# Input layer in 64-row halves with its bank copies shared out, in a fused convolution and spectral-gating kernel

## The chip, the cores and the metric

One NeuronCore of a Trainium2 chip runs the whole program. The metric is the device time of one execution in microseconds; the profile page gives the span from the first to the last instruction, a little shorter.

## The reference, cut to what matters

The input is x of 16 images, 32 channels, 96 x 96 pixels, f32.

```python
x = x + conv9x9(gn(x), gaussian_taps) + bias              # L0, 32 -> 32 channels
y = conv1x1(gn(x), w_in) + b_in                           # 32 -> 64 channels: "the input layer"
f = rfft2(8x8 patches of y) * fft1
y = irfft2(complex(gelu(f.real), gelu(f.imag)) * fft2)
x = x + conv1x1(gelu(depthwise7x7(y) + b_dw), w_out) + b_out
```

gn is a group normalisation over 16 groups.

## The kernel before, in words

The program is software-pipelined over images. Pass `it` runs the 9x9 convolution of image `it`, the spectral part of image `it - 1` and the output layer of image `it - 2`, and prepares the first parts of image `it + 1`. There are 18 passes. Each is unrolled into 40 steps, and every engine has its own hand-ordered list of work per step; nothing but semaphores ties the lists together, so work waits behind whatever its engine was given earlier.

The convolution is done as 12 parts of 27 matmuls (`conv_part`, L870; 288 columns, f32r). `CONV_TO` spreads the 324 matmuls over the steps by `CONV_WEIGHT`. When part a is finished (`FINISH[a]`), VectorE adds its product into `x1` (`add_product`, L700 to L717; the sixth part of each half-image is followed by three batch-norm statistics). Five parts ahead, the input of a later part is prepared: `normalise` (VectorE, L661), `lean` (VectorE, L675), `mix_inner` (GpSimd, L395), `transform` (VectorE L685 or GpSimd L408), `split_high` (ScalarE, L471) and `split_low` (GpSimd, L417), the last three at step `SPLIT[a]`.

The early steps 0 to 8 hold the output layer, one unit a step: TensorE turns (`turn`, L883), ScalarE copies (L478), TensorE projects (`project`, L893), VectorE adds (`add_out`, L798). ScalarE normalises the input `xbn` at steps 6 to 8 (L514).

The input layer runs at steps 9 to 17, one unit a step: two f32 matmuls over all 128 rows (L968; the image lies in four bands of 32 channels over the partitions, so `win` is block-diagonal with 256 columns), into one of the four PSUM banks that `two_ps` and `inv_ps` lend. VectorE adds the bias row and writes the patch layout (L757). An f32 matmul appears as two records.

The spectral part takes 16 groups m of four channels. `forward` (L910) is at step 18 + m, `scale_spectrum` (VectorE, L727), `gelu_spectrum` (ScalarE, L501) and `weigh` (GpSimd, L424) follow, `inverse` (L923) is at step 20 + m, `to_z` (VectorE, L739) and `odd_to_z` (ScalarE, L487) copy out, SyncE moves the sides by DMA (L354), and `depthwise` (L941) with `gelu_pixels` (ScalarE, L494) is at step 24 + m. From step 20 on the steps go in pairs: at an even n TensorE does the convolution share, `forward(n)`, both inverses, both depthwise steps, `forward(n+1)`, and at n + 1 only convolution. VectorE's order for a pair is: what is finished or prepared at n, then scale(n), to_z(n), to_z(n+1), scale(n+1). The first `forward` of a pass waits for all of the patches.

Of the kernel before, what the change touches and what calls it, by code (L numbers as in the profile page):

```python
# [70 lines left out]
STEPS = 40  # L71
WIN_STEP, DFT_STEP, IDFT_STEP, DW_STEP = 9, 18, 20, 24
XBN_STEP = 6
# [40 lines left out]
def build(nc, x, l0_weight, l0_bias, w_in, b_in, fft1, fft2, dw_taps, b_dw, w_out, b_out,  # L114
          c_dft, c_idft, c_ident, c_group, c_grid, out):
    ctx = ExitStack()
    with ctx:
# [16 lines left out]
        dw = sb("dw", [P, C2, 2, PX])  # L134
        win = sb("win", [P, C2, BANDS])
        bin_row = sb("bin_row", [P, C2])
# [58 lines left out]
        xbn_ready = sem("xbn_ready")  # L195
        win_done, win_ready = sem("win_done"), sem("win_ready")
        dft_done, idft_done = sem("dft_done"), sem("idft_done")
# [6 lines left out]
        stored = sem("stored")  # L204
        NWIN = BR * PAIRS // 2
        X1_ADDS = CHUNKS * ADDS[-1]
# [16 lines left out]

        def win_units(n):

            return range(n - WIN_STEP, n - WIN_STEP + 1) if 0 <= n - WIN_STEP < NWIN else range(0)

# [21 lines left out]

        def new_chunks(it, n, conv, prep):  # L250

            return [(i, t // PARTS) for a in range(ACCS) if conv and FINISH[a] == n for i, t in target(it, a, prep) if t % PARTS == 0]

# [125 lines left out]
        def _(pool):  # L379
# [52 lines left out]
            def one_pass(it, conv, prep, spectral):  # L432
                last = it - 1
                for n in range(STEPS):
                    if spectral and n == GN2_STEP + 4:
                        inverse_std(gn2, veps2, rstd2, last)
                    if prep and n == STATS_STEP + 7:
                        inverse_std(gn1, veps1, rstd1, it + 1)
                    for i, s in new_chunks(it, n - 2, conv, prep):
# [20 lines left out]
        def _(act):  # L460
# [42 lines left out]
            def one_pass(it, parity, seen, conv, prep, spectral, output):  # L503
                last = it - 1
                for n in range(STEPS):
# [3 lines left out]
                    if spectral and 0 <= r < BR:  # L509

                        if r == 0:
                            act.wait_ge(norm2, it)
                            act.wait_ge(relayed[1 - parity], RELAYS * seen)
                        nc.scalar.activation(xbn[:, r].rearrange("p c (y x) -> p y c x", y=PATCH),  # L514
                                             xb[:, 1 - parity, PATCH * r:PATCH * (r + 1), :].rearrange("p y (c x) -> p y c x", c=PC),
                                             ACT.Identity, bias=gn2[:, 7:8], scale=gn2[:, 6:7]).then_inc(xbn_ready, 1)
                    steps = taken(n, conv) if spectral else ()
                    if len(steps) < 2:
# [26 lines left out]
            for q in range(BANDS):  # L545
                nc.scalar.activation(win[C * q:C * q + C, :, q], win_in[C * q:C * q + C, :], ACT.Copy).then_inc(win_laid, 1)
            one_pass(0, 0, 0, True, True, False, False)
# [10 lines left out]
        def _(dve):  # L558
# [118 lines left out]
            def transform(i, a):  # L677
# [7 lines left out]
                v.scalar_tensor_tensor(xt[:, a % 2, :, :], left, scale, right, ALU.mult, ALU.add).then_inc(xt_dve, 1)  # L685

            def add_product(it, parity, a, half):

# [52 lines left out]
            def one_pass(it, parity, seen, conv, prep, spectral, output):  # L741
# [3 lines left out]
                for n in range(STEPS):  # L745
# [6 lines left out]
                    if spectral and n == GN2_STEP + 4:  # L752
                        group_norm(gn2, last, rstd2, norm2)
                    for w in (win_units(n) if spectral else ()):

                        dve.wait_ge(win_done, NWIN * last + w + 1)
                        v.tensor_tensor(patches[:, :, :].rearrange("p o (q t) -> p o q t", q=BANDS)[:, :, :, 2 * w:2 * w + 2],  # L757
                                        win_ps[w % 4][:, :].rearrange("p (t o q) -> p o q t", t=2, o=C2),
                                        bin_row[:, :].unsqueeze(2).unsqueeze(3).broadcast_to([P, C2, BANDS, 2]), ALU.add).then_inc(win_ready, 1)
                    steps = taken(n, conv) if spectral else ()  # L760
# [18 lines left out]
                    for i, s in new_chunks(it, n - 1, conv, prep):  # L779
                        lean(i, s)  # L780
# [4 lines left out]
                    for i, s in new_chunks(it, n, conv, prep):  # L785
                        normalise(i, parity if i is it else 1 - parity, s)
                    if len(steps) == 2:
# [58 lines left out]
        def _(pe):  # L846
# [99 lines left out]
            def one_pass(it, first, conv, prep, spectral, output):  # L946
                last = it - 1
                for n in range(STEPS):
# [7 lines left out]
                    if output and 1 <= n <= UNITS:  # L956
                        project(it - 2, n - 1)
                    for w in (win_units(n) if spectral else ()):

                        r = 2 * w // PAIRS  # L960
                        pe.wait_ge(xbn_ready, BR * last + r + 1)
                        if w >= 4:
                            pe.wait_ge(win_ready, NWIN * last + w - 3)
                        if w == 2 and output:
                            pe.wait_ge(out_ready, UNITS * last)
                        for t in (2 * w, 2 * w + 1):
                            j = t % PAIRS
                            done = mm(win_ps[w % 4][:, BANDS * C2 * (t % 2):BANDS * C2 * (t % 2 + 1)],  # L968
                                      xbn[:, r, 2 * j:2 * j + 2, :].rearrange("p a n -> p (a n)"),
                                      win[:, :, :].rearrange("p o q -> p (o q)"), start=True, stop=True)  # L970
                        done.then_inc(win_done, 1)
                    if steps:
# [110 lines left out]
```

## Time and profile before

| | us |
|---|---|
| median of 3 runs | 1812.28 (1811.53 to 1813.46) |
| the profiled execution, its own time | 1815.23 |
| its span in the trace | 1812.7 |

The mean granted TensorE clock is 0.99. A timeline row reads: start, length, engine, line, operation, tiles, shapes, count, and in brackets the engine's idle time before it and what ended that. A matmul's length includes the pipeline behind it, so a row's start against the next row's start tells the pace, not the length.

### The profile page before, as it was taken

Reading aid. Unit: us, or ns where it says so; the run is one execution under the profiler, and the core shown is the slowest. Engines: PE = TensorE matmul, PEld = TensorE weight load, DVE = VectorE, ACT = ScalarE, POOL = GpSimd, SP = SyncE. Lnnn points to the kernel's source line nnn. Section 1 sums busy time; section 2 is a strip of 40 time slices with the busy share of each in tenths; the row PEclk is TensorE's granted clock in tenths of the full one; section 3 lists DMA queues with packets and bytes.
Section 4 is the critical chain, followed back from the end, with each engine's and each line's share of the span. In section 5 each row is a group of like instructions: output and inputs, shape, how many; then the busy total and the mean of one; then the engine's idle time right before and its main releaser. Section 6 shows DMA issues by size and latency. Waiting matters only on the chain.

```text
span 1812.7 us, 39586 instructions
## 1 busy us (share of the span) xinstructions
PE 1673.6 (92%) x14208; PEld 1449.2 (80%) x14208; DVE 1200.1 (66%) x2833; ACT 847.8 (47%) x1954; POOL 619.4 (34%) x683
## 2 busy tenths in 40 slices
PE   0499999999999999999999999999999999999986
PEld 0498888888888888888889788888978888888855
DVE  8848577584866758476684857668485765848472
ACT  1314536364353635535363544626354462645554
POOL 2334334142432414344242433424243342424130
PEclk9999999999999999999999999999999999999988
DMA  7121233323223332322334232233423333322232
GB/s 134 23 53 44 67 66 80 77 67 72 65 65 69 83 77 68 73 62 64 66 86 80 62 72 59 73 67 80 86 57 71 64 75 66 78 59 59 57 77 62
DMA packets 219803, 125.29 MB, mean 69 GB/s; under 512 B 118744, under 2 KB 217432, under 8 KB 217432
## 3 DMA queue, kind: packets, MB, share of 16 engines
q1 hardware_dynamic: 219608, 122.76, 31.1%
q8 instruction: 114, 1.87, 0.5%
q14 instruction: 81, 0.66, 0.1%
HBM read 23.59 MB, written 18.87 MB: 23 GB/s over the span
## 4 chain that ended last, share of the span: by engine, by line
PE 32%; issue 29%; POOL 18%; DVE 12%; ACT 4%; SPq 2%; DMA 2%; POOLq 1%; DVEq 0%; ACTq 0%
PE conv_ps L870 12%; POOL yg L424 11%; PE inv_ps L893 6%; PE dw_ps L941 4%; POOL x_lo L417 3%; PE two_ps L883 3%; DVE patches L757 3%; DVE st L649 2%; SPq L354 2%; PE two_ps L968 2%; ACT z L487 2%; DMA zside<-z 2%; PE inv_ps L968 1%; PE two_ps L910 1%; POOL xt L408 1%
## 5 line engine op out<-in xcount | busy, mean ns | idle before, releaser
L870 PE MATMUL conv_ps<-x_hi,taps_lo 128*128 128x288 f32 x1728 | 566.2, 328 | 0.0
L870 PE MATMUL conv_ps<-x_hi,taps_hi 128*128 128x288 f32 x1728 | 528.6, 306 | 23.0 <-DVE taps_lo L828 21.1
L870 PE MATMUL conv_ps<-x_lo,taps_hi 128*128 128x288 f32 x1728 | 529.0, 306 | 0.0
L424 POOL TENSOR_TENSOR yg<-yg,fft_col 80x576 f32<-80x576 f32 x256 | 292.6, 1143 | 487.7 <-ACT yg L501 487.7
L739 DVE COPY z<-inv_ps 64x288 f32<-64x288 f32 (+2 forms) x768 | 332.4, 433 | 58.5 <-PE inv_ps L923 38.8
L870 PEld LDWEIGHTS conv_ps<-x_hi,taps_hi 128*128 128x128 f32 x1728 | 327.8, 190 | 45.1 <-DVE taps_lo L828 21.2
L870 PEld LDWEIGHTS conv_ps<-x_lo,taps_hi 128*128 128x128 f32 x1728 | 327.8, 190 | 32.2 <-issue 31.4
L870 PEld LDWEIGHTS conv_ps<-x_hi,taps_lo 128*128 128x128 f32 x1728 | 327.4, 189 | 24.9 <-issue 19.1
L501 ACT ACTIVATE yg<-yg 80x576 f32<-80x576 f32 x256 | 175.2, 684 | 299.8 <-DVE yg L727 299.7
L487 ACT ACTIVATE z<-inv_ps 64x288 f32<-64x288 f32 (+2 forms) x768 | 302.0, 393 | 23.1 <-PE inv_ps L923 4.4
L417 POOL TENSOR_TENSOR x_lo<-xt,x_hi 128x288 fp32r<-128x288 f32 x192 | 153.4, 799 | 375.2 <-ACT x_hi L471 375.2
L727 DVE TENSOR_TENSOR yg<-two_ps,fft_col 80x288 f32<-80x288 f32 x512 | 209.1, 448 | 92.6 <-PE two_ps L910 90.0
L471 ACT ACTIVATE x_hi<-xt 128x288 fp32r<-128x288 f32 x192 | 84.7, 442 | 379.7 <-POOL xt L408 268.4
L941 PE MATMUL dw_ps<-z,dw 128*64 128x144 f32 x2048 | 218.9, 289 | 19.3 <-DMA zside<-z 10.9
L941 PE MATMUL dw_ps<-zside,dw 96*64 96x144 f32 x2048 | 217.4, 287 | 0.0
L910 PE MATMUL two_ps<-patches,dft 64*80 64x288 f32 x1024 | 184.3, 437 | 26.0 <-DVE patches L757 21.2
L494 ACT ACTIVATE pix<-dw_ps,bdw_col 128x144 f32<-128x144 f32 x512 | 156.9, 380 | 67.8 <-PE dw_ps L941 65.3
L923 PEld LDWEIGHTS inv_ps<-yg,idft 80*64 80x64 f32 x2048 | 118.0, 137 | 71.4 <-issue 36.0
L923 PE MATMUL inv_ps<-yg,idft 80*64 80x144 f32 x2048 | 163.9, 296 | 7.7 <-POOL yg L424 7.1
L798 DVE SCALAR_TENSOR_TENSOR xb<-inv_ps,bout_col,xb 128x256 f32<-128x256 f32 x144 | 69.7, 484 | 140.9 <-PE inv_ps L893 139.0
L941 PEld LDWEIGHTS dw_ps<-z,dw 128*64 128x64 f32 x2048 | 137.3, 137 | 27.4 <-DMA zside<-z 14.6
L893 PE MATMUL inv_ps<-yg,wout 128*128 128x256 f32 x576 | 150.7, 385 | 3.3 <-ACT yg L478 3.3
(107 smaller groups left out, 1752.7 us busy)
## 6 DMA issues: line engine op xcount, KB each, us to landing
zside<-z SPq DMA_DIRECT2D x768, 78.0 KB, 2.8
x<-in_x_dram SPq DMA_DIRECT2D x64, 288.0 KB, 5.9
xb<-x SPq DMA_DIRECT2D x256, 72.0 KB, 2.1
out_dram<-xb SPq DMA_DIRECT2D x64, 288.0 KB, 4.4
dw<-in_dw_taps_dram SPq DMA_DIRECT2D x4, 1024.0 KB, 15.2
wout<-in_w_out_dram SPq DMA_DIRECT2D x8, 4.0 KB, 2.0
zside<-in_c_grid_dram SPq DMA_DIRECT2D x1, 121.5 KB, 2.1
xb<-in_l_weight_dram SPq DMA_DIRECT2D x4, 12.0 KB, 1.7
```

The costliest lines, as they stand in the source:

```text
L417: pool.tensor_tensor(x_lo[:, a % PARTS, :, PAD9:PAD9 + W], xt[:, a % 2, :, :], x_hi[:, a % PARTS, :, PAD9:PAD9 + W].bitcast(F32), ALU.subt ...
L424: pool.tensor_tensor(spectrum[0:NFR, m % YRING], spectrum[0:NFR, m % YRING], fft2_col[0:NFR, GC * m:GC * (m + 1)].unsqueeze(2).broadcast_t ...
L487: nc.scalar.activation(to, pixels, ACT.Copy).then_inc(z_odd, 1)
L494: nc.scalar.activation(pix[:, 2 * m + a, :], dw_ps[m % 2][:, NPATCH * a:NPATCH * (a + 1)], ACT.Gelu, bias=bdw_col[:, 2 * m + a:2 * m + a + ...
L501: nc.scalar.activation(spectrum[0:NFR, m % YRING], spectrum[0:NFR, m % YRING], ACT.Gelu).then_inc(gelu1, 1)
L727: v.tensor_tensor(spectrum[0:NFR, m % YRING].rearrange("f c (n p) -> f p c n", p=2)[:, p], two_ps[p][0:NFR, 0:GC * NPOS].rearrange("f (c n ...
L739: v.tensor_copy(to, pixels).then_inc(z_even, 1)
L870: done = mm(conv_ps[a % CONV_BANKS][:, 0:CN], taps[:, j, dx, :], data[:, j, :, dx:dx + W], start=(i == 0), stop=(i == MACS - 1))
L893: done = mm(inv_ps[u % 2][:, 0:UQ * PX], wout[:, c].rearrange("p q o -> p (q o)"), turned[:, u % 2, :, PX * c:PX * (c + 1)].rearrange("p e ...
L910: done = mm(two_ps[p][0:NFR, 0:GC * NPOS], dft[PX * p:PX * (p + 1), 0:NFR], data, start=True, stop=True)
L923: done = mm(inv_ps[m % 2][PX * c:PX * (c + 1), NPATCH * a:NPATCH * (a + 1)], idft[0:NFR, :], spectrum[0:NFR, m % YRING, 2 * a + c, :], sta ...
L941: done = mm(dw_ps[m % 2][PX * c:PX * (c + 1), NPATCH * a:NPATCH * (a + 1)], dw[0:rows, ch, side, :], data.rearrange("p (r c) -> p r c", c= ...
```

## The change: what it does, and the diff

- The input layer's 18 matmuls a pass (128 rows, 256 columns) become 36 (64 rows, 128 columns), issued alternately for rows 0 to 63 and 64 to 127, each half into a PSUM bank of its own. They stand in three bursts ("trips") of 12, at steps 10, 13 and 16, instead of nine units at steps 9 to 17. A trip fills four banks with 384 columns each, and the next trip waits until all four are emptied.
- Of the 12 bank copies of a pass, VectorE does eight with the bias as before. In trips 0 and 1, banks 1 and 3 are copied by ScalarE without bias, and GpSimd then adds the bias row in place in SBUF.
- `CONV_WEIGHT` is changed: steps 1 to 17 hold 81 convolution matmuls instead of 49, step 0 holds 17 instead of 20, and steps 18 to 39 hold 226 instead of 255. So the parts finish at other steps.
- From step 20 on, preparations are put at the odd step of a pair (`settled`), behind both spectra of the pair, and VectorE's `transforms` there come after `add_product`.

| part a | 0 | 1 | 2 | 3 | 4 | 5 | 6 | 7 | 8 | 9 | 10 | 11 |
|---|---|---|---|---|---|---|---|---|---|---|---|---|
| finished at step, before | 3 | 12 | 18 | 20 | 22 | 24 | 27 | 30 | 32 | 35 | 37 | 39 |
| finished at step, after | 3 | 9 | 14 | 18 | 20 | 22 | 25 | 28 | 31 | 34 | 37 | 39 |
| `SPLIT`, before | 4 | 15 | 19 | 21 | 23 | 25 | 28 | 33 | 33 | 36 | 38 | 39 |
| `SPLIT`, after | 4 | 12 | 15 | 19 | 21 | 23 | 27 | 31 | 33 | 35 | 39 | 39 |

```diff
-WIN_STEP, DFT_STEP, IDFT_STEP, DW_STEP = 9, 18, 20, 24
+WIN_TRIPS = (10, 13, 16)
+WIN_POS = PAIRS // 2
+DFT_STEP, IDFT_STEP, DW_STEP = 18, 20, 24
-CONV_WEIGHT = [20 if n == 0 else 3 if n < DFT_STEP else 16 if n < IDFT_STEP else 14 if n < DW_STEP
+CONV_WEIGHT = [20 if n == 0 else 5 if n < 10 else 6 if n < DFT_STEP else 16 if n < IDFT_STEP else 14 if n < DW_STEP
...
+def settled(n):
+    return n if n < IDFT_STEP else n | 1
+NORMAL = {a: settled(FINISH[a]) for a in range(ACCS) if (a + AHEAD) % PARTS == 0}
+LEAN = {a: settled(FINISH[a] + 1) for a in NORMAL}
+MIX = {a: settled(LEAN[a] + 1) for a in NORMAL}
-    SPLIT.append(min(STEPS - 1, max([FINISH[_a] + (1 if (_a + AHEAD) % PARTS else 3), *SPLIT[-1:]])))
+    SPLIT.append(min(STEPS - 1, max([settled(FINISH[_a] + (3 if _a in NORMAL else 1)), *SPLIT[-1:]])))
...
+        LENT = [(r, bank) for r in range(len(WIN_TRIPS) - 1) for bank in (1, 3)]
...
 # GpSimd, after the step's preparations
+                    for r in (win_trips(n) if spectral else ()):
+                        for k, (t, bank) in enumerate(LENT):
+                            if t == r:
+                                pool.wait_ge(win_copied, len(LENT) * last + k + 1)
+                                to, _ = win_bank(r, bank)
+                                pool.tensor_tensor(to, to, win_bias(), ALU.add).then_inc(win_biased, 1)
 # ScalarE, ahead of the step's split_high
+                        for bank in (b for t, b in LENT if t == r):
+                            act.wait_ge(win_done, NWIN * last + 4 * r + bank + 1)
+                            nc.scalar.activation(to, product, ACT.Copy).then_inc(win_copied, 1)
 # VectorE
-                    for i, a in ahead(it, n, conv, prep):
-                        if a % PARTS >= POOL_PARTS:
-                            transform(i, a)
+                    if n < IDFT_STEP:
+                        transforms(it, n, conv, prep)
...
                     for a in (finished(n) if conv else ()):
                         add_product(it, parity, a, 0)
...
+                    if n >= IDFT_STEP:
+                        transforms(it, n, conv, prep)
 # TensorE: the first forward
-                        pe.wait_ge(win_ready, NWIN * (last + 1))
+                        pe.wait_ge(win_ready, DVE_BANKS[-1] * (last + 1))
+                        pe.wait_ge(win_biased, len(LENT) * (last + 1))
 # TensorE: the input layer
+                        if r:
+                            pe.wait_ge(win_ready, DVE_BANKS[-1] * last + DVE_BANKS[r])
+                            pe.wait_ge(win_copied, len(LENT) * last + 4 * r - DVE_BANKS[r])
+                        for third in range(2):
+                            for t in range(WIN_POS):
+                                for h in range(2):
+                                    rows = slice(PX * h, PX * (h + 1))
+                                    done = mm(win_ps[2 * third + h][:, P * t:P * (t + 1)],
+                                              xbn[rows, r, 2 * j:2 * j + 2, :].rearrange("p a n -> p (a n)"),
+                                              win[rows].rearrange("p o q -> p (o q)"), start=True, stop=True)
```

## Rows read from the trace of the kernel before

**Rows 1.** The page's head: span, then busy time, share and instructions of TensorE.

```profile
span 1812.7 us, 39586 instructions
PE 1673.6 (92%) x14208; PEld 1449.2 (80%) x14208; DVE 1200.1 (66%) x2833; ACT 847.8 (47%) x1954; POOL 619.4 (34%) x683
```

**Rows 2.** Waits of the whole run: who waited for whom, us, times, longest.

```profile
PE two_ps L910 <- DVE patches L757: 21.2, 15, 1.5
```

**Rows 3.** Timeline of TensorE: the last depthwise pair of two successive passes.

```profile
856.46 0.47 PE L941 MATMUL dw_ps<-z,dw 128*64 128x144 f32 x4 [0.40 <-DMA zside<-z]
...
963.27 0.47 PE L941 MATMUL dw_ps<-z,dw 128*64 128x144 f32 x4 [0.33 <-DMA zside<-z]
```

**Rows 4.** Timeline of TensorE: first two of nine input-layer units, three convolution matmuls between.

```profile
879.24 1.03 PE L968 MATMUL two_ps<-win,zside 128*128 128x256 f32 x4
...
880.51 1.02 PE L968 MATMUL two_ps<-win,zside 128*128 128x256 f32 x4
```

**Rows 5.** Timeline of TensorE: 15 successive convolution matmuls (first and last), a forward transform, convolution.

```profile
894.23 0.29 PE L870 MATMUL conv_ps<-x_hi,taps_hi 128*128 128x288 f32 x1
...
896.12 0.29 PE L870 MATMUL conv_ps<-x_hi,taps_lo 128*128 128x288 f32 x1
896.34 0.72 PE L910 MATMUL two_ps<-patches,dft 64*80 64x288 f32 x4
896.99 0.40 PE L870 MATMUL conv_ps<-x_hi,taps_hi 128*128 128x288 f32 x1
897.23 0.30 PE L870 MATMUL conv_ps<-x_lo,taps_hi 128*128 128x288 f32 x1
```

**Rows 6.** Timeline cut to 896.35 to 896.40 us: weight loads in flight.

```profile
896.34 0.15 PEld L910 LDWEIGHTS two_ps<-patches,dft 64*80 64x80 f32 x2 [0.17 <-issue]
```

**Rows 7.** Groups by line and shape, whole run: busy us, mean ns, idle before.

```profile
L424 POOL TENSOR_TENSOR yg<-yg,fft_col 80x576 f32<-80x576 f32 x256 | 292.6, 1143 | 487.7 <-ACT yg L501 487.7
L708 DVE SCALAR_TENSOR_TENSOR x<-conv_ps,x 128x288 f32<-128x288 f32 x256 | 100.3, 449 | 54.8 <-PE conv_ps L870 54.8
L478 ACT ACTIVATE yg<-two_ps 128x512 f32<-128x512 f32 x144 | 84.1, 594 | 127.0 <-PE two_ps L883 127.0
L757 DVE TENSOR_TENSOR patches<-two_ps,bin_row 128x512 f32<-128x512 f32 x80 | 54.9, 686 | 19.4 <-PE two_ps L968 19.4
L395 POOL TENSOR_TENSOR mix<-xn 128x288 f32<-128x288 f32 x32 | 26.1, 815 | 207.4 <-DVE xn L661 203.7 <-DVE xn L665 3.8
```

**Rows 8.** Windows: length, busy by engine, from the first unit to the first forward.

```profile
879.24:893.34 14.10, 12.64 (x73) 11.46 (x71) 12.18 (x25) 0.44 (x1) 3.15 (x4) 1.00 0.36 85
```

**Rows 9.** Timeline of TensorE: the output layer's projection in step 6.

```profile
873.53 1.13 PE L893 MATMUL inv_ps<-yg,wout 128*128 128x256 f32 x4 [0.18 <-ACT yg L478]
```

**Rows 10.** Timeline: the pair at step 22 (TensorE, then VectorE, then GpSimd) and the next inverses.

```profile
906.85 0.71 PE L910 MATMUL two_ps<-patches,dft 64*80 64x288 f32 x4
908.63 0.71 PE L910 MATMUL two_ps<-patches,dft 64*80 64x288 f32 x4
913.23 0.47 PE L923 MATMUL inv_ps<-yg,idft 80*64 80x144 f32 x4
...
907.62 0.82 DVE L727 TENSOR_TENSOR yg<-two_ps,fft_col 80x288 f32<-80x288 f32 x2 [0.73 <-PE two_ps L910]
...
912.76 1.14 POOL L424 TENSOR_TENSOR yg<-yg,fft_col 80x576 f32<-80x576 f32 x1 [2.38 <-ACT yg L501]
```

**Rows 11.** Timeline of VectorE: the sixth part of a half-image is added, with its statistics.

```profile
860.61 0.46 DVE L713 TENSOR_TENSOR x<-x,conv_ps 128x288 f32<-128x288 f32 x1 [5.28 <-PE conv_ps L870]
861.10 1.48 DVE L717 BATCH_NORM_STATS2 st<-x 128x6 f32<-128x384 f32 x3
```

**Rows 12.** Timeline, steps 32 to 36: gelu of spectrum 32, then second inverse of pair 34, first depthwise of pair 36.

```profile
944.38 0.68 ACT L501 ACTIVATE yg<-yg 80x576 f32<-80x576 f32 x1 [2.59 <-DVE yg L727]
...
950.62 0.71 PE L923 MATMUL inv_ps<-yg,idft 80*64 80x144 f32 x8 [0.45 <-POOL yg L424]
...
957.41 0.47 PE L941 MATMUL dw_ps<-z,dw 128*64 128x144 f32 x4 [0.63 <-ACT pix L494]
```

More of the change, by code:

```diff
@@ L134, in build @@
         dw = sb("dw", [P, C2, 2, PX])
-        win = sb("win", [P, C2, BANDS])
+        win = sb("win", [P, C2, 2])
         bin_row = sb("bin_row", [P, C2])
@@ L195, in build @@
         xbn_ready = sem("xbn_ready")
-        win_done, win_ready = sem("win_done"), sem("win_ready")
+        win_done, win_ready, win_copied, win_biased = sem("win_done"), sem("win_ready"), sem("win_copied"), sem("win_biased")
         dft_done, idft_done = sem("dft_done"), sem("idft_done")
@@ L204, in build @@
         stored = sem("stored")
-        NWIN = BR * PAIRS // 2
+        NWIN = 4 * len(WIN_TRIPS)
+        LENT = [(r, bank) for r in range(len(WIN_TRIPS) - 1) for bank in (1, 3)]
+        DVE_BANKS = [4 * r - sum(t < r for t, _ in LENT) for r in range(len(WIN_TRIPS) + 1)]
         X1_ADDS = CHUNKS * ADDS[-1]
@@ L222, in wait_xt, with win_bank, win_bias, win_trips @@
                 engine.wait_ge(xt_dve, DVE_PARTS * (CHUNKS * i + s) + j - POOL_PARTS + 1)
-        def win_units(n):
-            return range(n - WIN_STEP, n - WIN_STEP + 1) if 0 <= n - WIN_STEP < NWIN else range(0)
+        def win_bank(r, bank):
+            third, h = divmod(bank, 2)
+            at = PAIRS * r + WIN_POS * third
+            return (patches[:, :, :].rearrange("p o (q t) -> p o q t", q=BANDS)[:, :, 2 * h:2 * h + 2, at:at + WIN_POS],
+                    win_ps[bank][:, 0:P * WIN_POS].rearrange("p (t o q) -> p o q t", t=WIN_POS, o=C2))
+        def win_bias():
+            return bin_row[:, :].unsqueeze(2).unsqueeze(3).broadcast_to([P, C2, 2, WIN_POS])
+        def win_trips(n):
+            return [r for r, step in enumerate(WIN_TRIPS) if step == n]
         def halo_parts(m, c):
@@ L248, in ahead, with new_chunks @@
             return [t for a in range(ACCS) if conv and SPLIT[a] == n for t in target(it, a, prep)]
-        def new_chunks(it, n, conv, prep):
-            return [(i, t // PARTS) for a in range(ACCS) if conv and FINISH[a] == n for i, t in target(it, a, prep) if t % PARTS == 0]
+        def new_chunks(steps, it, n, conv, prep):
+            return [(i, t // PARTS) for a in steps if conv and steps[a] == n for i, t in target(it, a, prep)]
         block = ctx.enter_context(nc.Block())
@@ L438, in one_pass @@
                         inverse_std(gn1, veps1, rstd1, it + 1)
-                    for i, s in new_chunks(it, n - 2, conv, prep):
+                    for i, s in new_chunks(MIX, it, n, conv, prep):
                         mix_inner(i, s)
@@ L516, in one_pass @@
                                              ACT.Identity, bias=gn2[:, 7:8], scale=gn2[:, 6:7]).then_inc(xbn_ready, 1)
+                    for r in (win_trips(n) if spectral else ()):
+                        for bank in (b for t, b in LENT if t == r):
+                            act.wait_ge(win_done, NWIN * last + 4 * r + bank + 1)
+                            to, product = win_bank(r, bank)
+                            nc.scalar.activation(to, product, ACT.Copy).then_inc(win_copied, 1)
                     steps = taken(n, conv) if spectral else ()
@@ L545, in _ @@
             for q in range(BANDS):
-                nc.scalar.activation(win[C * q:C * q + C, :, q], win_in[C * q:C * q + C, :], ACT.Copy).then_inc(win_laid, 1)
+                nc.scalar.activation(win[C * q:C * q + C, :, q % 2], win_in[C * q:C * q + C, :], ACT.Copy).then_inc(win_laid, 1)
             one_pass(0, 0, 0, True, True, False, False)
@@ L685, in transform, with transforms @@
                 v.scalar_tensor_tensor(xt[:, a % 2, :, :], left, scale, right, ALU.mult, ALU.add).then_inc(xt_dve, 1)
+            def transforms(it, n, conv, prep):
+                for i, a in ahead(it, n, conv, prep):
+                    if a % PARTS >= POOL_PARTS:
+                        transform(i, a)
             def add_product(it, parity, a, half):
@@ L753, in one_pass @@
                         group_norm(gn2, last, rstd2, norm2)
[L754 to L759, printed above, removed]
+                    for r in (win_trips(n) if spectral else ()):
+                        for bank in range(4):
+                            if (r, bank) not in LENT:
+                                dve.wait_ge(win_done, NWIN * last + 4 * r + bank + 1)
+                                to, product = win_bank(r, bank)
+                                v.tensor_tensor(to, product, win_bias(), ALU.add).then_inc(win_ready, 1)
                     steps = taken(n, conv) if spectral else ()
@@ L775, in one_pass @@
                         add_product(it, parity, a, 1)
-                    for i, a in ahead(it, n, conv, prep):
-                        if a % PARTS >= POOL_PARTS:
-                            transform(i, a)
-                    for i, s in new_chunks(it, n - 1, conv, prep):
-                        lean(i, s)
+                    if n < IDFT_STEP:
+                        transforms(it, n, conv, prep)
+                        for i, s in new_chunks(LEAN, it, n, conv, prep):
+                            lean(i, s)
                     for a in (finished(n) if conv else ()):
@@ L784, in one_pass @@
                             add_product(it, parity, a, 1)
-                    for i, s in new_chunks(it, n, conv, prep):
+                    if n >= IDFT_STEP:
+                        transforms(it, n, conv, prep)
+                    for i, s in new_chunks(NORMAL, it, n, conv, prep):
                         normalise(i, parity if i is it else 1 - parity, s)
+                    if n >= IDFT_STEP:
+                        for i, s in new_chunks(LEAN, it, n, conv, prep):
+                            lean(i, s)
                     if len(steps) == 2:
@@ L957, in one_pass @@
                         project(it - 2, n - 1)
-                    for w in (win_units(n) if spectral else ()):
-                        r = 2 * w // PAIRS
+                    for r in (win_trips(n) if spectral else ()):
                         pe.wait_ge(xbn_ready, BR * last + r + 1)
-                        if w >= 4:
-                            pe.wait_ge(win_ready, NWIN * last + w - 3)
-                        if w == 2 and output:
+                        if r:
+                            pe.wait_ge(win_ready, DVE_BANKS[-1] * last + DVE_BANKS[r])
+                            pe.wait_ge(win_copied, len(LENT) * last + 4 * r - DVE_BANKS[r])
+                        elif output:
                             pe.wait_ge(out_ready, UNITS * last)
[L966 to L971, printed above, removed]
+                        for third in range(2):
+                            for t in range(WIN_POS):
+                                j = WIN_POS * third + t
+                                for h in range(2):
[3 more added lines that the diff above has]
+                                              win[rows].rearrange("p o q -> p (o q)"), start=True, stop=True)
+                                    if t == WIN_POS - 1:
+                                        done.then_inc(win_done, 1)
                     if steps:
```

## The prediction

> **What bounds the kernel now.** I read the page's head first: TensorE is busy for 92% of the span, the others for 34 to 66% [rows 1]. A busy TensorE is not one at its peak, so I went on to the pace in its timeline and to who waits for whom. One pass takes 106.8 us from one last depthwise pair to the next [rows 3], and inside it TensorE moves almost without a pause. The pauses are few and have names: the first forward transform waits for VectorE's patches, 15 times, 1.4 us each [rows 2]; a projection waits for ScalarE [rows 9]; the tail of the spectral part has some [rows 3, 12]. So a microsecond taken from TensorE's own work counts in full, as long as no new wait takes its place. Other engines matter only through the order of their lists.
>
> **The input layer on TensorE.** 15 successive convolution matmuls start 0.135 us apart (894.23 to 896.12 over 14) [rows 5]. Two units start 1.27 us apart with three such matmuls between [rows 4], so one unit costs 1.27 - 0.41 = 0.86 us: four records of 256 columns, 0.216 us each. Nine units are 7.8 us a pass. A record of 128 columns would cost half, 0.108 us.
>
> What two row halves cost together is shown by the forward transform, which already uses 64 rows each. Its four records of 288 columns would need 0.97 us one after the other, but the convolution goes on 0.65 us after its start [rows 5], and a cut through its beginning shows two weight loads in flight at once [rows 6]. From the convolution ahead to the second behind it is 1.11 us, less two convolution intervals 0.84 us. Two records of 0.243 us account for 0.49; the other 0.35 us is the price of going in and out of halves, with the first load uncovered. A trip has 24 records, 12 pairs: 12 x 0.108 + 0.35 + 0.04 for a longer first load (128 columns instead of 80) = 1.69 us. Three trips are 5.1 us, **2.7 us a pass less**. Bounds: a pair might go no faster than the convolution's 0.135 us, the closest that rows show 128-column loads to follow one another here (2.0 us a trip, 1.8 less a pass); if the halves did not overlap at all, 24 x 0.108 + 0.39 = 3.0 us a trip, 1.2 us a pass more. I take the first, as the forward transform is the same arrangement.
>
> The Trainium skill ("TensorEngine Tiling (Array Packing)", Key Properties) says that tiles load and multiply in parallel and that a change of tiling mode drains the engine; rows 5 and 6 agree on both, with 0.35 us for the way in and out. Its page "TensorE: Matmul & The Clock Gate" (LDWEIGHTS) speaks against the change: a load's time goes with its columns and not its rows, columns over 1.2 GHz, so 72 half-height loads of 128 columns would be, as an estimate from that page, 7.7 us a pass if they ever queued up behind one another, and the gain would be nothing.
>
> **The wait for the patches.** From the first unit to the first forward VectorE is busy 12.18 of 14.10 us [rows 8]; it is the late one there. After: nine copies at 0.686 go (6.2 us) and eight of 384 columns come. Their price lies between 0.51 (in proportion) and 0.686 [rows 7]; I take 0.55, nearer to the proportion because the fixed part is small: 4.4 us. Part 2 now finishes at step 14, so four adds of 0.449 [rows 7] come into the stretch (1.8 us), and the last output add (about as long as one of these) falls out. VectorE needs 12.18 - 6.2 + 4.4 + 1.8 - 0.45 = 11.7 us from the first trip. TensorE is at the first forward after three trips and 46 convolution matmuls, 5.1 + 6.2, and a small group mean: 11.5 us. The wait shrinks from 1.4 to about 0.3: **1.1 us less**, between 0 and 1.4.
>
> The four copies on ScalarE (0.45 to 0.594 each [rows 7]) fall where it is idle: it is busy 0.44 us in that stretch [rows 8]. GpSimd's adds of 384 elements lie between 0.815 (288) and 1.143 (576) [rows 7]; I take 0.95. GpSimd is busy 3.15 of 14.10 us there [rows 8], which hides four of them, 3.8 us, if the order allows. Order after the start of trip 0: ScalarE's first copy ends at 1.45, two adds to 3.4, two mixes to 5.0, the transform of part 6 to 5.8, ScalarE's split of it to 6.2, its two copies of trip 1 to 7.2. Trip 2 is due at 2 x 1.69 + 31 x 0.135 = 7.6. So it costs nothing, with 0.4 us to spare.
>
> **The early steps.** With some 1.5 more convolution matmuls a step, ScalarE's copy, which was late at step 6 [rows 9], has 0.2 us a step more. **0.3 us less** (0 to 0.4). The convolution matmuls themselves are only moved.
>
> **What is late next.** The new finishing steps put VectorE's work in worse places, and the shorter convolution share of a pair (17 or 18 matmuls instead of 19 or 20, 0.3 us) takes slack away.
>
> - Pair 22. Part 5 now ends with the last matmul ahead of forward(22). Its add and three statistics take 1.97 us [rows 11] and stand ahead of scale(22). Before, scale started 0.77 us after the forward [rows 10]; now 0.2 + 1.97 = 2.2 us after it. Forward(23) needs scale(22) out of its bank. It came 1.78 us after forward(22), when the scale had ended at 0.77 + 0.82 = 1.59 [rows 10]; now it can't before 3.0. **1.2 us more** (0.3 to 1.5): no depthwise work stands between yet, which hid this at step 24.
> - Step 24. From scale(22) to the end of weigh(23) is 907.62 to 913.90, 6.28 us [rows 10]; now it ends at 2.2 + 6.28 = 8.5. The second inverse was due at 913.23 + 0.49, 6.87 after forward(22), now 6.87 + 1.2 - 0.27 = 7.8. **0.5 us more** than the little that it waited before.
> - Step 31. GpSimd's two mixes and a transform (0.8 each [rows 7]) now stand between weigh(31) and ScalarE's split of the next image's first part, and that split stands ahead of gelu(32). Gelu(32) started at 944.38 [rows 12]; by this it comes about 1.3 us later against TensorE, which itself comes 0.3 earlier, and the second inverse of pair 34, which waited 0.45 [rows 12], waits about 2.1. The depthwise waits behind it, 0.63 [rows 12] and 0.33 [rows 3], go in return. **0.5 us more** (0 to 1.2).
> - Step 39. Two transforms now come after part 11's add and statistics. 0.3 + 1.97 + 0.45 for a transform + two splits of 0.44 + the copy of 0.594 = 4.2 us after the last convolution matmul; the first projection is due after 19 matmuls and two turns (8 records of 0.108) at 3.5. **0.6 us more** (0 to 1).
> - Step 19: split_low of a part that VectorE now makes goes ahead of weigh(19). **0.2 us more** (0 to 0.8, one such operation).
>
> **The sum.** A pass: -2.7 - 1.1 - 0.3 + 1.2 + 0.5 + 0.5 + 0.6 + 0.2 = -1.1 us. 15 passes: -16.5. The last image has no successor to prepare, and the last spectral pass has no convolution to be late behind: 2 us more together. -18.5 from 1815.2 is 1796.7; the profiled execution was 3 us above the median, so **1794 us**.
>
> **Rivals.**
>
> 1. The new waits mostly don't come, because each is worked out from one pass and a neighbour's slack may swallow it. Then -4.1 a pass in the extreme, -64 us, 1748; half of them: 1770. For it: before, additions of like size at steps 24 and 30 cost nothing that shows. Against: at step 22 no depthwise work stands in between. 0.20.
> 2. The new waits are larger than this or hand on to one another: another 1.1 us a pass brings it to no change, 1812, and it goes to some 1828. For it: TensorE's lead over weigh shrinks at every pair. 0.15.
> 3. Slower through one mechanism: GpSimd's in-place add on runs of three elements is slow. Then ScalarE's split at step 12, its copies behind it and trip 2 are late by twice the excess less 0.4 us. From 1.7 us an add (0.95 + (0.4 + 1.1) / 2) the gain is gone; at 2.2 us, 1828. Rows 7 speak against it, but none has this layout. 0.10.
> 4. Half-height loads or matmuls go one by one: +1.2 instead of -2.7 on TensorE, and the patches are no longer late: about +2.4 a pass, 1848. Rows 6 speak against it. 0.07.
>
> My own sum has 0.48, with 1780 to 1806. A measurement tells about 0.2%, 3.6 us, from no change. Below 1808.7: 0.73; within: 0.09; above 1815.9: 0.18. The range from 1766 to 1818 leaves out the ends of the first and third and all of the fourth.
>
> **What would show it.** Trips of 24 records in about 1.7 us, with weight loads x2 in flight: else rival 4. The wait of the first forward for patches near 0.3 us. A wait of forward(23) for VectorE of over 1 us: the heaviest step of the sum; its absence speaks for rival 1. Longer waits of the second inverse at steps 24 and 34 for GpSimd. GpSimd's adds near 0.95 us. The prediction is wrong if stalls at steps 22, 31 and 39 are absent or doubled.

## The result, and the profile after

| | before | after |
|---|---|---|
| median | 1812.28 us (1811.53 to 1814.06) | 1824.19 us (1821.96 to 1827.42) |
| ratio after / before | | 1.0066, 95% [1.0051, 1.0081] |
| the profiled execution, its own time | 1815.23 us | 1825.43 us |
| its span | 1812.7 us | 1823.4 us |
| mean granted TensorE clock | 0.99 | 0.979 |

The change made the kernel 0.7% slower, clear of the noise. The forecast was 1794 us and faster, with a range that ended at 1818. In the span, -18.5 us were forecast and +10.7 came: 29 us had to be found.

The head of the page after, against [rows 1]. TensorE is busy for less time, in a longer span:

```profile
span 1823.4 us, 40910 instructions
PE 1660.0 (91%) x14784; PEld 1426.2 (78%) x14784; DVE 1179.6 (65%) x2817; ACT 882.2 (48%) x2018; POOL 682.5 (37%) x747
```

**What was forecast came.** The timeline of TensorE after, at a trip (it answers to [rows 4]; the last convolution ahead, the 24 records of the two halves, the convolution behind):

```profile
884.45 0.30 PE L913 MATMUL conv_ps<-x_lo,taps_hi 128*128 128x288 f32 x1
884.75 0.94 PE L1015 MATMUL two_ps<-win,zside 64*128 64x128 f32 x12
885.50 0.87 PE L1015 MATMUL inv_ps<-win,zside 64*128 64x128 f32 x12
886.29 0.40 PE L913 MATMUL conv_ps<-x_hi,taps_lo 128*128 128x288 f32 x1
886.53 0.30 PE L913 MATMUL conv_ps<-x_hi,taps_hi 128*128 128x288 f32 x1
```

From the convolution ahead to the second behind it is 2.08 us, less two convolution intervals of 0.135 [rows 5] 1.81 us for this trip, 5.4 us a pass. The view joins records by tile: the two rows of 12 hold both halves. Record by record the first of each half start 7 ns apart, the later ones 36 ns, and a pair starts every 0.11 us. The weight loads of the halves are in flight together, as in [rows 6], and do not queue up behind one another; the view cut to 884.98 to 885.02 us:

```profile
884.83 0.33 PEld L1015 LDWEIGHTS two_ps<-win,zside 64*128 64x128 f32 x4
```

The groups by line and shape after (busy us, mean ns, idle before), against [rows 7]: VectorE's copy of 384 columns, ScalarE's, and GpSimd's add.

```profile
L798 DVE TENSOR_TENSOR patches<-inv_ps,bin_row 128x384 f32<-128x384 f32 x64 | 34.1, 554 | 0.4
L550 ACT ACTIVATE patches<-two_ps 128x384 f32<-128x384 f32 x32 | 18.3, 571 | 36.2 <-PE two_ps L1015 36.2
L472 POOL TENSOR_TENSOR patches<-patches,bin_row 128x384 f32<-128x384 f32 x64 | 58.1, 932 | 122.4 <-ACT patches L550 122.4
```

The timeline of TensorE after, the places that the prediction named (in brackets the idle time and its end): first forward, second forward of pair 22, second inverse of step 24, second inverse of pair 34.

```profile
896.88 0.72 PE L954 MATMUL two_ps<-patches,dft 64*80 64x288 f32 x4 [0.29 <-DVE patches L798]
...
912.58 0.72 PE L954 MATMUL two_ps<-patches,dft 64*80 64x288 f32 x4 [1.09 <-DVE yg L766]
918.04 0.71 PE L967 MATMUL inv_ps<-yg,idft 80*64 80x144 f32 x8 [0.38 <-POOL yg L447]
...
954.50 0.71 PE L967 MATMUL inv_ps<-yg,idft 80*64 80x144 f32 x8 [1.51 <-POOL yg L447]
```

**What was not forecast.** The images run in a loop of two passes on ScalarE, VectorE and SyncE. The end of a pass, step 39 into the next pass's first projection, looks like this where ScalarE's list stands in the middle of its loop (timeline of ScalarE, then TensorE, after):

```profile
866.13 0.81 ACT L500 ACTIVATE x_hi<-xt 128x288 fp32r<-128x288 f32 x2 [3.42 <-DVE xt L719]
866.85 1.06 ACT L507 ACTIVATE yg<-two_ps 128x512 f32<-128x512 f32 x2
...
867.48 1.13 PE L936 MATMUL inv_ps<-yg,wout 128*128 128x256 f32 x4 [0.38 <-ACT yg L507]
```

and like this one pass later, where ScalarE's list comes to the end of its loop:

```profile
971.71 0.81 ACT L500 ACTIVATE x_hi<-xt 128x288 fp32r<-128x288 f32 x2 [3.42 <-DVE xt L719]
975.10 1.08 ACT L507 ACTIVATE yg<-two_ps 128x512 f32<-128x512 f32 x2 [2.58 <-issue]
...
975.75 2.07 PE L936 MATMUL inv_ps<-yg,wout 128*128 128x256 f32 x4 [3.08 <-ACT yg L507]
```

Between the split and the copy ScalarE stands for 2.58 us, and no other engine's work ends that gap ("issue"): this is the loop's turn-round. The waits of the whole run count five of them, and on TensorE what hung on them (us, times, longest):

```profile
ACT yg L507 <- issue: 12.5, 5, 2.6
PE inv_ps L936 <- ACT yg L507: 18.5, 16, 3.1
PE inv_ps L967 <- POOL yg L447: 31.9, 46, 1.5
PE two_ps L954 <- DVE yg L766: 17.9, 17, 1.1
PE two_ps L954 <- DVE patches L798: 5.7, 15, 1.3
```

Before, the same turn-round cost next to nothing. ScalarE was through with its splits early, and its gap at the same loop's end was closed by TensorE, not by itself (ScalarE before; in the middle of the loop, at 862 us, the gap has the same 2.67 us):

```profile
966.05 0.44 ACT L471 ACTIVATE x_hi<-xt 128x288 fp32r<-128x288 f32 x1
969.17 0.60 ACT L478 ACTIVATE yg<-two_ps 128x512 f32<-128x512 f32 x1 [2.67 <-PE two_ps L883]
```

And the pause has an echo. The windows of after from this wait on (length; busy time of TensorE, its weight loads, VectorE, ScalarE and GpSimd; granted clock, DMA share, GB/s): the wait, the stretch behind it, the rest up to the next trip.

```profile
972.60:975.80 3.20, 0.12 (x2) 0.05 (x1) 0.32 (x2) 0.70 (x2) 1.17 (x2) 0.84 0.55 119
975.80:981.60 5.80, 5.80 (x20) 5.16 (x20) 0.48 (x1) 0.98 (x2) 0.00 (x0) 0.50 0.63 114
981.60:995.80 14.20, 14.20 (x90) 13.18 (x89) 6.62 (x19) 6.78 (x10) 1.30 (x2) 1.00 0.29 40
```

In the second row TensorE is busy without a gap and has only 20 matmuls in 5.8 us: the granted clock is 0.50, 1.2 GHz instead of 2.4, after 3.1 us in which TensorE stood. Before, no stretch between 136 and 1744 us has this clock. After has eleven of them, eight of 3.4 us and three of 6.8 us, some 48 us in all: five with the boundary waits of the loop's ends, six with waits of about 1.5 us for GpSimd at pair 34, of which there are 14. The Trainium skill ("TensorE: Matmul & The Clock Gate", Part 1: The HAM clock gate) says that an idle TensorE loses its fast clock; the trace agrees here, with the 0.50 above. It does not follow every wait: before had 14 waits of 1.46 us for the patches between the same times, none with a low clock behind it. By an estimate from the 0.50, a stretch of 3.4 us in which TensorE always has work costs half of itself, 1.7 us.

So the passes, without the first and the last, fall into three kinds. From the first input-layer matmul of one pass to that of the next it takes 105.2 to 105.6 us where neither happens, 107.1 to 107.2 us where the clock is low behind pair 34, and 109.9 to 111.6 us in the five passes that hold an end of ScalarE's loop. Before it was 106.2 to 107.0 us. Five times some 5.5 us and four times 1.65 us are 34 us; without them the span would be some 1789 us, by this estimate.

### The profile page after: what moved, and what is told of

Read it like the earlier page. It is cut to its first block, busy times and chain, and to the rows that moved or that the text cites. A ratio compares the mean times of both kernels' runs of the same rounds, so it can differ in the third digit from the quotient of the medians.

```text
span 1823.4 us, 40910 instructions
## 1 busy us (share of the span) xinstructions
PE 1660.0 (91%) x14784; PEld 1426.2 (78%) x14784; DVE 1179.6 (65%) x2817; ACT 882.2 (48%) x2018; POOL 682.5 (37%) x747
## 4 chain that ended last, share of the span: by engine, by line
issue 48%; POOL 23%; PE 18%; DVE 5%; ACT 4%; POOLq 1%; SPq 1%; DMA 1%; DVEq 0%; ACTq 0%
POOL yg L447 10%; PE conv_ps L913 7%; POOL x_lo L440 6%; PE dw_ps L985 5%; PE inv_ps L967 2%; POOL patches L472 2%; PE two_ps L954 2%; ACT z L516 2%; POOL xt L431 2%; PE inv_ps L936 1%; POOL mix L435 1%; ACT pix L523 1%; POOL gn L453 1%; POOL mix L434 1%; POOL mix L418 1%
## 5 line engine op out<-in xcount | busy, mean ns | idle before, releaser
L913 PE MATMUL conv_ps<-x_hi,taps_hi 128*128 128x288 f32 x1728 | 538.6, 312 | 22.2 <-DVE taps_lo L871 21.1
L913 PE MATMUL conv_ps<-x_hi,taps_lo 128*128 128x288 f32 x1728 | 540.4, 313 | 0.0
L967 PE MATMUL inv_ps<-yg,idft 80*64 80x144 f32 x2048 | 172.5, 300 | 33.6 <-POOL yg L447 31.9
L936 PE MATMUL inv_ps<-yg,wout 128*128 128x256 f32 x576 | 157.2, 397 | 18.5 <-ACT yg L507 18.5
```

The lines of the kernel that those rows point to most:

```text
L913: done = mm(conv_ps[a % CONV_BANKS][:, 0:CN], taps[:, j, dx, :], data[:, j, :, dx:dx + W], start=(i == 0), stop=(i == MACS - 1))
L936: done = mm(inv_ps[u % 2][:, 0:UQ * PX], wout[:, c].rearrange("p q o -> p (q o)"), turned[:, u % 2, :, PX * c:PX * (c + 1)].rearrange("p e ...
L967: done = mm(inv_ps[m % 2][PX * c:PX * (c + 1), NPATCH * a:NPATCH * (a + 1)], idft[0:NFR, :], spectrum[0:NFR, m % YRING, 2 * a + c, :], sta ...
```

## The experiments

All were timed beside the kernel before on the same chip; ratios are against it, with their 95% interval. Each is an edit of the changed kernel unless it says otherwise. They ran in three sets on three chips, and the kernel before took 1813.0 to 1814.0 us in each, so times of different sets are set against one another below.

**The late transforms alone, forward and back.** The first puts the two transforms of step 39 ahead of VectorE's `add_product` again, so that the splits, and with them the end of ScalarE's list, come early.

```diff
-                    if n < IDFT_STEP:
+                    if n < IDFT_STEP or n == STEPS - 1:
                         transforms(it, n, conv, prep)
...
-                    if n >= IDFT_STEP:
+                    if IDFT_STEP <= n < STEPS - 1:
                         transforms(it, n, conv, prep)
```

> The kernel after, with VectorE's two transforms of step 39 put back ahead of the last part's add and statistics. Theory (the loss is at the pass boundary: ScalarE's two splits come late, its list then reaches the end of its two-pass loop late, the loop's turn-round of some 2.6 us lies open in five passes, and the clock falls after the pause): the wait of the first projection goes in all passes (0.5 us) and the 3.2 us ones with their half-clock stretches too, 5 x 5.4 + 14 x 0.5 = 34 us less than the 1824 of after, some 1790, and under the kernel before. Rival (the clock falls after the waits at step 34 as well and the rest of the loss is spread over steps 20 to 34): under 10 us less, 1815 or more.

Measured: 1794.7 us, 0.9890 [0.9872, 0.9908]. All boundary waits are gone, and the first projection at a loop's end starts without one:

```profile
748.61 1.03 PE L937 MATMUL inv_ps<-yg,wout 128*128 128x256 f32 x4
```

What stays is pair 34's wait, with the low clock behind it in eight passes, from the third of them on in every second one (periods 105.0 and 106.6 us). Its windows here, the wait and the two stretches behind it:

```profile
834.60:836.40 1.80, 0.78 (x10) 0.78 (x12) 1.49 (x4) 0.00 (x0) 1.72 (x3) 0.90 0.49 126
836.40:839.40 3.00, 3.00 (x30) 2.99 (x28) 2.40 (x4) 2.80 (x7) 2.29 (x3) 0.50 0.21 53
839.40:850.00 10.60, 10.60 (x112) 9.87 (x110) 1.19 (x3) 3.49 (x11) 0.80 (x1) 1.00 0.19 47
```

The mirror image: the kernel before, with the transforms of step 39 put behind `add_product` and part 10's split moved to step 39.

```diff
+SPLIT[10] = STEPS - 1
...
-                    for i, a in ahead(it, n, conv, prep):
-                        if a % PARTS >= POOL_PARTS:
-                            transform(i, a)
+                    def transforms():
+                        for i, a in ahead(it, n, conv, prep):
+                            if a % PARTS >= POOL_PARTS:
+                                transform(i, a)
+                    if n < STEPS - 1:
+                        transforms()
...
+                    if n == STEPS - 1:
+                        transforms()
```

> The kernel before with one part of the change alone: the transforms of parts 15 and 16 both at step 39 and behind the last part's add and statistics. Theory: the first projection waits 0.5 us in every pass and 3 us in the five passes that end ScalarE's loop, where the clock falls too: 14 x 0.5 + 5 x 5 = some 30 us more, about 1843. Rival (the loop's turn-round stays hidden, only the transforms are late): 5 to 8 us more, about 1819.

Measured: 1839.93 us, 1.0139 [1.0119, 1.0158]. The five loop's ends have waits of 2.8 us and periods of 109.6 to 113.2 us, and behind three of the five waits comes a low clock, 13.7 us in all, where there was none. This one part, put into the kernel before, costs 26 us.

**Is it the loop's end, or only the late split?** The splits stay late, but ScalarE's loop over pairs of passes is written out, so that its list has no end to come to.

```diff
-            with act.Fori(0, B // 2 - 2) as pair:
+            for pair in range(B // 2 - 2):
```

> The kernel after with ScalarE's two-pass loop written out, all else as it is: ScalarE's list has no loop end any more. Theory: the 3.2 us waits become 0.5 us ones as in the other passes, and the half-clock stretches behind them go: 5 x 5.4 = 27 us less, about 1797. Rival (the late transforms alone make the long waits, in the passes in which something else is late too, and the loop has nothing to do with it): 1824, no change.

Measured: 1794.27 us, 0.9898 [0.9881, 0.9916]. VectorE's loop still has its end, so that is not what made the waits. Both kinds of boundary look alike now (TensorE, one of each, and the waits of the run):

```profile
747.80 1.13 PE L936 MATMUL inv_ps<-yg,wout 128*128 128x256 f32 x4 [0.30 <-ACT yg L507]
853.18 1.13 PE L936 MATMUL inv_ps<-yg,wout 128*128 128x256 f32 x4 [0.30 <-ACT yg L507]
```

```profile
PE inv_ps L936 <- ACT yg L507: 4.5, 16, 0.3
```

The same edit in the kernel before tells whether the loop's end cost anything there.

```diff
 # the kernel before
-            with act.Fori(0, B // 2 - 2) as pair:
+            for pair in range(B // 2 - 2):
```

> The kernel before with ScalarE's two-pass loop written out. Theory (there ScalarE reaches the end of its loop 2.6 us before TensorE needs it, so the turn-round is hidden): no change, 1813. Rival (the loop costs something in the kernel before too): 5 us or more less.

Measured: 1810.66 us, 0.9983 [0.9973, 0.9994]: 0.17%, some 3 us, against 30 us in the changed kernel. So the turn-round lay almost wholly behind other work before.

**Pair 34.** To the first experiment is added that the split of the next image's first part goes from step 31 to 33, out of gelu(32)'s way.

```diff
+    if _a == 7:
+        SPLIT[-1] = 33
```

> The kernel after with the transforms of step 39 ahead as in the first run of this set, and the split of the next image's first part at step 33 instead of 31. Theory: the second inverse of pair 34 no longer waits 1.6 us but some 0.5, the depthwise of steps 36 and 38 wait up to 1 us in return, and the half-clock stretches that begin behind step 34 in some passes (3.4 us each, 1.6 us lost) go: 5 to 10 us less than the first run, about 1782. Rival (the clock falls for another reason than these pauses): the half-clock stretches stay, and the time is within 3 us of the first run.

Measured: 1779.86 us, 0.9815 [0.9800, 0.9830], 14.8 us less than the first experiment, where 5 to 10 were expected; its eight low stretches at 1.7 us make 13.6 of them. No low clock between 143 and 1705 us; periods 104.2 to 105.7 us. The waits of TensorE show the long ones for GpSimd gone, and a wait of a depthwise step for ScalarE in their place (1.0 us, in step 36), which costs no clock; pair 22's is untouched:

```profile
PE two_ps L957 <- DVE yg L768: 17.9, 17, 1.1
PE dw_ps L988 <- ACT pix L525: 13.7, 14, 1.0
PE inv_ps L970 <- POOL yg L449: 10.7, 32, 0.8
```

**The two parts of the change that the prediction valued.** Both are edits of this last version (1779.86 us). First the order of the halves: all of the upper half's records, then all of the lower's.

```diff
-                            for t in range(WIN_POS):
-                                j = WIN_POS * third + t
-                                for h in range(2):
+                            for h in range(2):
+                                for t in range(WIN_POS):
+                                    j = WIN_POS * third + t
```

> The third run of the first set with the trips' matmuls in another order: in each third all three positions of the upper rows, then all three of the lower, so that neighbours mostly use the same half. All else equal. Theory (the halves overlap only as neighbours): a trip takes up to 3.0 us instead of 1.8, 3 x 1.2 us in 16 passes, 45 to 58 us more than 1780, some 1830. Rival (TensorE pulls the other half's work ahead, or loads bound both orders): no change, 1780.

Measured: 1790.23 us, 0.9868 [0.9850, 0.9887], 10 us more than with alternation. Both expectations missed. The trip takes 0.3 us longer, three trips 0.9 us a pass; the first forward, which comes later, no longer waits, and gives some of that back. From pass to pass 0.5 us is left, 6 us over the 13 inner passes. About half of the 10 us stands elsewhere in the profiled executions: behind the last input layer the low clock lasts 45 us here and 34 us with alternation, and nothing shows that the order of the halves made it so. The longer trip is far from 24 records one after the other:

```profile
549.71 0.30 PE L916 MATMUL conv_ps<-x_lo,taps_hi 128*128 128x288 f32 x1
550.01 1.01 PE L1018 MATMUL two_ps<-win,zside 64*128 64x128 f32 x10
550.98 0.94 PE L1018 MATMUL inv_ps<-win,zside 64*128 64x128 f32 x10
551.84 0.40 PE L916 MATMUL conv_ps<-x_hi,taps_lo 128*128 128x288 f32 x1
```

From the first record to the convolution it is 1.83 us, where 24 records at 0.11 us one after the other would take 2.6 us: the halves still overlap. Record by record, the first ones stand alone, and from 0.30 us after the first on they start two at a time, 2 to 4 ns apart. So the prediction's rival of halves that go one by one was not near, even without the strict order.

Second the lending: VectorE does all twelve copies.

```diff
-        LENT = [(r, bank) for r in range(len(WIN_TRIPS) - 1) for bank in (1, 3)]
+        LENT = []
```

> The third run of the first set with all 12 bank copies on VectorE and none on ScalarE and GpSimd. Theory (VectorE is the late one before the first forward): four more copies of some 0.47 us at the pace of a queue, 1.9 us a pass, 25 to 30 us more than 1780, about 1807, as a longer wait for patches at the first forward and at trip 2. Rival (the copies have cover, the lending only loads ScalarE and GpSimd): 1780 or less.

Measured: 1796.13 us, 0.9908 [0.9894, 0.9922], 16 us more, where 25 to 30 were expected. In the inner passes the trips then wait 0.85 us a pass (the view names no releaser; what was changed is who empties the banks), and a pass takes 1.05 us longer. The mechanism is as expected, at about half its size.

**Pair 22, and a queue that was not looked at.** To the version of 1779.86 us is added that the sixth part's `add_product`, when it falls on an even step from 20 on, goes behind both spectra of its pair.

```diff
+                    held = [a for a in (finished(n) if conv and len(steps) == 2 else ()) if a % PARTS == PARTS - 1]
                     for a in (finished(n) if conv else ()):
+                        if a in held:
+                            continue
                         add_product(it, parity, a, 0)
...
                         scale_spectrum(last, n + 1 - DFT_STEP)
+                    for a in held:
+                        add_product(it, parity, a, 0)
+                        add_product(it, parity, a, 1)
```

> The third run of the first set (transforms of step 39 ahead, first split at step 33) and, at an even step from 20 on, the sixth part's add and statistics behind both spectra of the pair (this moves part 5's, at step 22). Theory (the 1.97 us ahead of scale(22) make forward(23) wait 1.15 us and the second inverse of step 24 another 0.47): both waits go, 1.1 to 1.6 us in each of 15 passes, 16 to 24 us less than the 1780 of that run: 1756 to 1764. Rival (the wait only moves on to the convolution or to the relay by DMA): within 5 us of 1780.

Measured: 1829.19 us, 1.0097 [1.0080, 1.0115], 49 us slower instead of faster. The waits of TensorE, and one of SyncE's that the version without this edit does not have:

```profile
PE dw_ps L994 <- DMA zside<-z: 44.4, 26, 3.1
PE two_ps L963 <- DVE yg L768: 1.8, 2, 0.9
SPq L388 <- DVE x L754: 40.1, 14, 3.3
```

Forward(23)'s wait is gone, as expected; but the depthwise step 26 now waits up to 3.1 us for its sides. SyncE, which moves them, first waits in its list for this very part's sum (the last row), to relay it by DMA, and the sides of pair 22 stand behind that. The low clock follows (some 58 us). The cause was then tried by moving this relay one step down SyncE's list:

```diff
-                    for a in (finished(n) if conv else ()):
+                    for a in (finished(n - 1) if conv and n else ()):
                         if a == PARTS - 1:
```

> The run with the sixth part's add behind both spectra, and on SyncE's queue the relay of the first two bands one step later, behind the sides of step 23. Theory (moving part 5's add made the relay wait for it at the head of SyncE's list, ahead of the sides of pair 22, and the depthwise of step 26 waited 2.5 us for them, after which the clock fell): that wait and the half-clock stretches go, and the gain expected of moving the add is there: 1756 to 1764. Rival (the sides are late for their own work, the add at the odd step delays them through VectorE): still over 1800.

Measured: 1764.93 us, 0.9733 [0.9718, 0.9748]. The wait for the sides is gone, and with it 64 us; the queue was the cause.

The depthwise wait of step 36 was tried in the versions with the late sixth part, with `SPLIT` 7 to 10 spread over steps 33, 35, 35 and 37 in place of 33, 33, 35 and 39, once without and once with the relay moved.

```diff
+SPLIT[7:11] = 33, 35, 35, 37
```

> The run above with the splits of parts 12, 13, 14 and 15 at steps 33, 35, 35 and 37 in place of 33, 33, 35 and 39. Theory (ScalarE's second split at step 33 keeps its copies of pair 34 waiting and so the depthwise of step 36, 1.1 us in most passes): most of that wait goes, 7 to 15 us less than the run above. Rival (the depthwise waits for the DMA of the sides anyway): no change, within 3 us.

Measured: 1812.74 us, 0.9998 [0.9988, 1.0007]: 16 us less than without the spread; step 26's wait stays, step 36's is gone.

> The run with the splits at steps 33, 35, 35 and 37, and the relay one step later as in the run beside it. Theory (the depthwise of step 36 waits 1.1 us for ScalarE, which the second split at step 33 keeps): some 7 to 15 us less than the run beside it, about 1748. Rival (the sides' DMA takes its place): the same time as the run beside it.

Measured: 1745.27 us, 0.9624 [0.9610, 0.9638], the fastest of all: 3.8% under the kernel before. That is 19.7 us less than without the spread, where 7 to 15 were expected; step 36's wait was 13.6 us of them, and the rest is not accounted for. Its waits on TensorE in the loop are down to those for the patches and some of 0.3 us for GpSimd, and every pass but the first and the last takes 102.2 to 102.4 us:

```profile
PE inv_ps L975 <- POOL yg L448: 8.6, 32, 0.8
PE two_ps L962 <- DVE patches L799: 5.2, 14, 1.3
```

## Why the prediction was wrong

**The step that failed is "Step 39"**, priced at 0.6 us in every pass. In the ordinary passes it is a little less: the projection waits 0.38 us in the row above, 0.3 us on the mean. In five passes the same lateness uncovers the turn-round of ScalarE's loop, 2.58 us, and the wait is 3.1 us, with the low clock behind it. The chain that the prediction worked out (the adds, the transform, the splits, the copy) left out what ScalarE does between the split and the copy where its list ends. The trace of before had it: the 2.67 us gap of ScalarE, closed by TensorE, was cover for the 2.58 us, and the step used it up. Undoing the step alone gives 29 us back (1824.19 to 1794.7), taking the loop's end alone away gives 30, and doing the step alone in the kernel before costs 26. The sizes fit: five times 5.5 us here and four times 1.65 us behind pair 34 are 34 us, and the span without them, 1789 us, is 5 us better than the forecast's 1794; 29 us had to be found.

**The same failing, smaller, in "Step 31".** The wait of pair 34 was forecast at about 2.1 us and is 1.5; the depthwise waits behind it went, as forecast, and the net is 0.3 us a pass for 0.5. What was missing is that the clock falls behind some of these waits, 1.7 us each time. Every wait of the sum was priced at its length.

The other terms, each at its measured size:

- The input layer: 1.81 us a trip for 1.69, 2.4 us less a pass (7.8 - 5.4) for 2.7. The pair's pace was 0.11 us as forecast; the way in and out was some 0.47 us for 0.39.
- The wait for the patches: 0.29 for 0.3 us, four copies on ScalarE (0.571 us, between the bounds) at no cost.
- The stall of step 6 [rows 9] is gone, as forecast; the wait at step 19's place came at 0.26 us for 0.2.
- GpSimd's add: 0.932 for 0.95 us; VectorE's copy: 0.554 for 0.55. Rival 3 falls.
- Pair 22: 1.09 us idle for 1.2. Step 24: 0.38 us for 0.5.
- Taken together: a pass with no loop's end and no low clock is 105.2 to 105.6 us, against 106.2 to 107.0 before: 1.1 us less, as in the sum. That it fits so well is in part luck: the terms at their measured sizes add to some -1.4 us, and no run shows where the other 0.3 us went.

**Which rival it was.** The second (larger waits that hand on to one another, up to 1828) by its time; but its reason, TensorE's shrinking lead over weigh, was not the cause. The first, that the new waits mostly don't come, is refuted: each came. The fourth is refuted by the pace of the halves.

What stays open: why a wait is followed by the low clock in some places and not in others: six of 14 at pair 34 (1.5 us), none of 14 for the patches before (1.46 us), all five at the loop's ends of the changed kernel and three of five at those of the kernel before with the late transforms (2.8 us). The runs show which waits, not what decides.

## What to carry to other kernels

Ask of each engine's list where its loop ends, and what hides the turn-round there; a step moved next to that place can cost the whole turn-round and not only its own length. Price a new pause of TensorE also by the stretch of half clock that may follow it, and look in the trace for whether it does. When an add or a split is moved, follow its result into every list that waits for it, the DMA queue's too: work that has nothing to do with it stands behind that wait.

## What the runs showed of the hardware beside this

- The turn-round of a long loop body took ScalarE 2.58 us, and VectorE 1.63 us in the row below (after, the first instruction of its next round). The Trainium skill ("Runtime: NRT & Kernel Launch", Instruction fetch mechanics) says that a taken branch out of the fetched window makes the engine wait for its instructions; a gap with no releaser at the loop's end alone agrees with that, and its going when the loop is written out does too. What fills the 2.58 us no run shows.

```profile
973.59 0.06 DVE L661 MEMSET gn<- 128x1 f32 x1 [1.63 <-issue]
```

- The clock fell with waits of 1.5 us for 3.4 us, and with waits of 2.7 to 3.1 us for 3.4 or 6.8 us; not with all of either (counted above).
- `lean` on VectorE and `mix_inner` on GpSimd grew longer where the new order put them side by side: after, the mixes that have a lean beside them take 1.02 us on the mean and the others 0.79 (before, 1.07 in the two that had one, 0.80 in the rest). The mean of `mix_inner` went from 0.815 us [rows 7] to 0.919 (the groups of after: GpSimd, then VectorE's `lean`, which had a mean of 0.472 us before).

```profile
L418 POOL TENSOR_TENSOR mix<-xn 128x288 f32<-128x288 f32 x32 | 29.4, 919 | 4.5 <-DVE xn L699 3.8 <-DVE xn L695 0.7
L709 DVE SCALAR_TENSOR_TENSOR mix<-xn 128x288 f32<-128x288 f32 x64 | 41.4, 687 | 0.5
```
